# A four-layer convolution kernel: spectral product looped with weights in half-transfers, Fourier transforms as pairs of half-width matmuls, mean-column symmetrisation by even and odd parts

### What is the reference?

```
x = x + conv3x3(_gn(x)) + bias                       # layer 0
x = x + scan_over_columns(_gn(x))                    # layer 1, a gated recurrence over W
x = x + irfft2(low_modes(rfft2(_gn(x)) * w2))        # layer 2, 16 x 16 modes
# layer 3
x_ = jnp.fft.rfftn(_gn(x), s=(64, 64))
y_ = jnp.einsum('oihw,bihw->bohw', kernel, x_)       # one 32 x 32 complex matrix for each of 64 x 33 frequencies
x = x + jnp.fft.irfftn(y_, s=(64, 64)) + bias
```

### What does the change do?

Four things are changed together.

- The large product keeps its first six steps unrolled and runs the other 27 in a hardware loop of three steps. The weight slots go from four of 512 KB to three, each in two halves of 256 KB with semaphores of their own. A half is reloaded when the tiles that read it have been multiplied (`half_mixed`, `mix_done`), and TensorE waits for the second half in the middle of a step.
- The PSUM bank of a step follows its number modulo three from step 5 on, where it was the chunk modulo four.
- The four kinds of transform matmuls are each written as two matmuls of 64 stationary columns that write the two halves of the PSUM partitions.
- The symmetrisation forms sums and differences for frequencies 1 to 31 and writes each pair of mirrored frequencies from them, where it went over 63 or 64 frequencies. Frequencies 0 and 32 are handled by one small addition.

```diff
-        w3_m = [w2_m[:, 1024 * i:1024 + 1024 * i] for i in range(4)]
+        w3_m = [[w2_m[:, 1024 * i + 512 * h:1024 * i + 512 * h + 512] for h in range(2)] for i in range(3)]
...
+        def bank_of(s_):
+            return s_ if s_ < 5 else (s_ + 1) % 3
...
-            ts = t_buf[0:C, :].rearrange("p (k b) -> p k b", b=B // 2)
-            back_ = slice(H - 1, 0, -1)
-            mirror = ALU.add if ri == 0 else ALU.subtract
+            own_sum = t_buf[0:C, :].rearrange("p (k b) -> p k b", b=B // 2)[:, 1:H // 2]
+            low, high, ends = slice(1, H // 2), slice(H - 1, H // 2, -1), slice(0, H, H // 2)
+
+            even, odd = (own_sum, n32[:, low]) if ri == 0 else (n32[:, low], own_sum)
             if k == 0:
-                return add(ts[:, 1:H], y0[:, 1:H], y0[:, back_], mirror)
+                return add(own_sum, y0[:, low], y0[:, high], ALU.add if ri == 0 else ALU.subtract)
             if k == 1:
-                return add(ts[:, 0:1], y0[:, 0:1], y0[:, 0:1], mirror)
+                own = y0 if ri == 0 else n32
+                return add(y0[:, ends], own[:, ends], own[:, ends], ALU.add)
             if k == 2:
-                return add(ts, ts, n32, ALU.subtract if ri == 0 else ALU.add)
+                return add(n32[:, low], n32[:, high], n32[:, low], ALU.subtract if ri == 0 else ALU.add)
             if k == 3:
-                return add(y0[:, 1:H], ts[:, 1:H], n32[:, back_], ALU.add)
-            return add(y0[:, 0:1], ts[:, 0:1], n32[:, 0:1], ALU.add)
+                return add(y0[:, low], even, odd, ALU.add)
+            return add(y0[:, high], even, odd, ALU.subtract)
...
-            for i in range(4):
-                sp.wait_ge(l2_done, i + 1)
-                sp.dma_start(w3_m[i], w3[:, i * 1024:(i + 1) * 1024]).then_inc(w3_in[i], 16)
-            sp.wait_ge(mix_done, 1)
-            sp.dma_start(w3_m[0], w9).then_inc(w3_in[0], 16)
-            with sp.Fori(1, NCHUNK // 4) as q:
-                for i in range(4):
-                    sp.wait_ge(mix_done, q * 4 + (i - 2))
-                    slot = (i + 1) % 4
-                    sp.dma_start(w3_m[slot], w3[:, ds(q * 4096 + i * 1024, 1024)]).then_inc(w3_in[slot], 16)
+            def weights_of(s_, chunk_=None):
+
+
+                for h in range(2):
+                    if isinstance(s_, int) and s_ < 3:
+                        if h == 0:
+                            sp.wait_ge(l2_done, s_ + 1)
+                    else:
+                        sp.wait_ge((half_mixed, mix_done)[h], s_ - 2)
+                    src = w9[:, 512 * h:512 * h + 512] if chunk_ is None else w3[:, ds(chunk_ * 1024 + 512 * h, 512)]
+                    yield src, h
+
+            for s_ in range(6):
+                for src, h in weights_of(s_, None if s_ == 4 else chunk_of(s_)):
+                    sp.dma_start(w3_m[s_ % 3][h], src).then_inc(w3_in[s_ % 3][h], 16)
+            with sp.Fori(0, (STEPS - 6) // 3) as i:
+                for k in range(3):
+                    for src, h in weights_of(i * 3 + (k + 6), i * 3 + (k + 5)):
+                        sp.dma_start(w3_m[k][h], src).then_inc(w3_in[k][h], 16)
...
+            def in_two(out, stationary, moving):
+
+                for o in (slice(0, P // 2), slice(P // 2, P)):
+                    last = mm(out[o], stationary[:, o], moving, start=True, stop=True)
+                return last
+
...
-                        last = mm(psum[:, (c // 3 + 4) % 8, 4 * PADK * (c % 3):4 * PADK * (c % 3) + 4 * PADK],
-                                  bw[:, :, c // 2, c % 2], cm["fw"],
-                                  start=True, stop=True)
+                        last = in_two(psum[:, (c // 3 + 4) % 8, 4 * PADK * (c % 3):4 * PADK * (c % 3) + 4 * PADK],
+                                      bw[:, :, c // 2, c % 2], cm["fw"])
...
-                        last = mm(psum[:, n, 2 * H * b:2 * H * b + 2 * H], bh[:, b, n % 2, 4 * (n // 2):4 * (n // 2) + 4], cm["fh"],
-                                  start=True, stop=True)
+                        k4, e = 4 * (n // 2), n % 2
+                        for i, half in enumerate((slice(k4, k4 + 2), slice(k4 + 2, k4 + 4))):
+                            last = mm(psum[P // 2 * i:P // 2 * (i + 1), n, 2 * H * b:2 * H * b + 2 * H], bh[:, b, e, half],
+                                      cm["fh"], start=True, stop=True)
...
-                wt = weights.rearrange("p (t r o) -> p t r o", r=2, o=C)
+                wt = [w_.rearrange("p (t r o) -> p t r o", r=2, o=C) for w_ in weights]
                 pl = planes.rearrange("p (t m) -> p t m", m=PLANES)
                 for k in range(CHUNK_T // 4):
-
+                    if k == 2 and second is not None:
+                        pe.wait_ge(*second)
...
+                    if k == 1 and second is not None:
+                        last.then_inc(half_mixed, 1)
...
-                pe.wait_ge(w3_in[s_ % 4], 16 * (s_ // 4 + 1))
-                pe.wait_ge(spread_act, 2 * s_ + 2)
-                pe.wait_ge(spread_pool, 2 * s_ + 2)
-                if s_ > 4:
-                    pe.wait_ge(y_moved, s_ - 4)
-                tiles(w3_m[s_ % 4], diag[s_ % 3], 4 if s_ == 4 else chunk_of(s_) % 4, mix_done, s_ >= 4)
-
-            for s_ in range(STEPS):
+                first = isinstance(s_, int) and s_ < 6
+                slot = s_ % 3 if first else k
+                use = s_ // 3 * 16 + 16 if first else i * 16 + 48
+                pe.wait_ge(w3_in[slot][0], use)
+                pe.wait_ge(spread_act, s_ * 2 + 2)
+                pe.wait_ge(spread_pool, s_ * 2 + 2)
+                if not first or s_ == 5:
+                    pe.wait_ge(y_moved, s_ - 3)
+                tiles(w3_m[slot], diag[slot], bank_of(s_) if first else (k + 1) % 3, mix_done, not first or s_ >= 4,
+                      (w3_in[slot][1], use))
+
+            for s_ in range(6):
                 if s_ == 4:
                     pe.wait_ge(stat3, STAT3)
                 mix(s_)
+            with pe.Fori(0, (STEPS - 6) // 3) as i:
+                for k in range(3):
+                    mix(i * 3 + (k + 6), k, i)
...
-                        last = mm(psum[:, n, P * i:P * i + P], kh[:, :, 2 * n + i // 2, i % 2], cm["ih"],
-                                  start=True, stop=True)
+                        last = in_two(psum[:, n, P * i:P * i + P], kh[:, :, 2 * n + i // 2, i % 2], cm["ih"])
...
-                            last = mm(psum[:, n, at_:at_ + 128], kwv[:, x_, n, i], cm["iw"], start=True, stop=True)
+                            last = in_two(psum[:, n, at_:at_ + 128], kwv[:, x_, n, i], cm["iw"])
...
-                v.tensor_copy(chunk(chunk_of(s_)), psum[:, chunk_of(s_) % 4, :]).then_inc(y_moved, 1)
+                v.tensor_copy(chunk(chunk_of(s_)), psum[:, bank_of(s_), :]).then_inc(y_moved, 1)
```

More of the change, by code:

```diff
@@ L203, in program @@
         w2_in = sem("w2_in")
-        w3_in = [sem(f"w3_in{i}") for i in range(4)]
+        w3_in = [[sem(f"w3_in{i}{h}") for h in range(2)] for i in range(3)]
         conv_zeroed, scan_zeroed, pads_zeroed, eps_set = map(sem, ("conv_zeroed", "scan_zeroed", "pads_zeroed", "eps_set"))
@@ L249, in program @@
         scaled_ready, spread_act, spread_pool = sem("scaled_ready"), sem("spread_act"), sem("spread_pool")
-        mix_done, y_moved = sem("mix_done"), sem("y_moved")
+        half_mixed, mix_done, y_moved = sem("half_mixed"), sem("mix_done"), sem("y_moved")
         nyq_moved, sym, sym_pool = sem("nyq_moved"), sem("sym"), sem("sym_pool")
@@ L819, in _, with tiles @@
             over_h(NG - 1, True)
-            def tiles(weights, planes, bank, done, starts=True):
-                wt = weights.rearrange("p (t r o) -> p t r o", r=2, o=C)
+            def tiles(weights, planes, bank, done, starts=True, second=None):
+                wt = [w_.rearrange("p (t r o) -> p t r o", r=2, o=C) for w_ in weights]
                 pl = planes.rearrange("p (t m) -> p t m", m=PLANES)
                 for k in range(CHUNK_T // 4):
+                    if k == 2 and second is not None:
+                        pe.wait_ge(*second)
                     for r, from_, to in ((0, 64, 192), (1, 0, 128)):
@@ L834, in tiles @@
                             t = 4 * k + q
-                            last = mm(o, wt[:, t, r, :], pl[:, t, from_:to], start=starts and k == 0 and r == 0,
-                                      stop=r == 1, skip_group_check=True)
+                            last = mm(o, wt[t // 8][:, t % 8, r, :], pl[:, t, from_:to],
+                                      start=starts and k == 0 and r == 0, stop=r == 1, skip_group_check=True)
+                    if k == 1 and second is not None:
+                        last.then_inc(half_mixed, 1)
                 last.then_inc(done, 1)
@@ L851, in _ @@
                 pe.wait_ge(l2_neg, 3 * (c + 1))
-                tiles(w2_m[:, 1024 * c:1024 * c + 1024], diag[c % 2], c, l2_done)
+                tiles([w2_m[:, 512 * h:512 * h + 512] for h in (2 * c, 2 * c + 1)], diag[c % 2], c, l2_done)
```

(11 more changed lines are left out.)

### Where does the old version spend its time?

How to read it: one execution, slowest core, us unless ns; L and a number is a source line. 1 busy time by engine, 2 the same in 40 slices (tenths; PEclk the granted TensorE clock), 3 DMA queues, 4 the chain that set the end, 5 groups by cost and what they waited for, 6 DMA issues and landing times.

```text
span 592.0 us, 26552 instructions
## 1 busy us (share of the span) xinstructions
PE 535.6 (90%) x10404; PEld 428.3 (72%) x10404; DVE 474.7 (80%) x1270; ACT 392.5 (66%) x832; POOL 300.8 (51%) x424
## 2 busy tenths in 40 slices
PE   3999999599999999999999999988788887999996
PEld 2333333487777777777778999988488776999995
DVE  7778977479899998989898777888877796477876
ACT  3555889767777777777677966775478875556441
POOL 7765654156666666666665212035577799121000
PEclk9999999989999999999999999999999999999999
DMA  6900000011111111111112200001337876003324
GB/s 227 385 7 0 2 2 4 14 39 44 36 44 37 42 41 39 44 36 44 40 40 63 100 2 0 0 1 48 98 114 245 252 227 207 5 1 143 142 123 162
DMA packets 21297, 45.90 MB, mean 78 GB/s; under 512 B 5104, under 2 KB 15600, under 8 KB 20352
## 3 DMA queue, kind: packets, MB, share of 16 engines
q1 hardware_dynamic: 20160, 44.97, 24.2%
q10 hardware_dynamic: 672, 0.15, 0.1%
q0 software_dynamic: 416, 0.07, 0.1%
HBM read 28.53 MB, written 8.39 MB: 62 GB/s over the span
## 4 chain that ended last, share of the span: by engine, by line
PE 43%; DVE 33%; issue 11%; ACT 5%; POOL 3%; DVEq 2%; DMA 1%; SPq 0%; POOLq 0%; ACTq 0%
DVE spec L1333 8%; PE psum L662 8%; PE psum L835 8%; DVE spec L1325 6%; DVE spec L1336 5%; PE psum L777 5%; PE psum L913 5%; PE psum L793 5%; PE psum L929 5%; DVE small L1218 4%; PE psum L902 3%; PE psum L761 2%; POOL work L373 2%; ACT work L299 2%; DVE spec L1328 2%
## 5 line engine op out<-in xcount | busy, mean ns | idle before, releaser
L697 PE MATMUL psum<-spec,matrices 128*32 128x128 f32 x3024 | 110.0, 279 | 14.1 <-ACT spec L1020 7.3
L697 PEld LDWEIGHTS psum<-spec,matrices 128*32 128x32 f32 x3024 | 76.9, 110 | 46.0 <-ACT spec L1020 46.0
L704 PE MATMUL psum<-spec,matrices 128*32 128x128 f32 x3024 | 108.1, 276 | 1.3 <-DMA spec<-work 1.3
L551 POOL TENSOR_TENSOR spec<-spec 64x128 f32<-64x128 f32 x126 | 70.7, 561 | 72.9 <-DVE spec L1336 72.9
L704 PEld LDWEIGHTS psum<-spec,matrices 128*32 128x32 f32 x3024 | 86.1, 111 | 4.2 <-issue 3.9
L662 PE MATMUL psum<-spec,matrices 128*64 128x512 f32 x384 | 85.6, 603 | 1.0 <-ACT spec L954 1.0
L835 PE MATMUL psum<-work 128*32 128x128 f32 x2368 | 70.9, 274 | 14.9 <-issue 9.4
L835 PEld LDWEIGHTS psum<-work 128*32 128x32 f32 x2368 | 64.3, 110 | 21.3 <-issue 20.2
L529 POOL TENSOR_SCALAR spec<-image,small 32x960 f32<-32x960 f32 (+1 forms) x48 | 55.5, 1157 | 33.6 <-PE psum L662 19.7
L545 POOL TENSOR_TENSOR image<-image,spec 128x128 f32 (+1 forms) x128 | 69.4, 542 | 0.0
L373 ACT ACTIVATE work<-work 32x768 f32<-32x768 f32 x66 | 55.7, 843 | 15.7 <-PE psum L835 11.1
(11 more groups left out here) (154 smaller groups left out, 927.1 us busy)
## 6 DMA issues: line engine op xcount, KB each, us to landing
work<-w_dram SPq DMA_DIRECT2D x33, 512.0 KB, 4.4
spec<-work SPq DMA_DIRECT2D x124, 64.0 KB, 1.9
image<-x_dram SPq DMA_DIRECT2D x3, 2048.0 KB, 11.7
out_dram<-image SPq DMA_DIRECT2D x3, 2048.0 KB, 6.3
image<-x_dram SPq DMA_DIRECT2D x4, 512.0 KB, 5.7
work<-w_dram SPq DMA_DIRECT2D x1, 2048.0 KB, 7.7
out_dram<-image SPq DMA_DIRECT2D x4, 512.0 KB, 2.9
kept<-const_dram SPq DMA_DIRECT2D x1, 192.0 KB, 5.4
```

What stands on the lines that cost most here:

```text
L551: nc.gpsimd.tensor_tensor(straddled(h, ROWS_01, 0), *of, ALU.subtract).then_inc(lower_ready[h], 1)
L697: last = mm(psum[QUARTERS[hm], 4 * h + g, 0:HB], sv[:, g, QUARTERS[hm]], moving[hm], start=starts, stop=True)
L704: last = mm(psum[q, 4 * h + g, 0:HB], sv[:, 3 + g, q], e, start=True, stop=stops)
```

### How long did it take before?

| quantity | before |
|---|---|
| median of 3 runs | 592.81 us (592.74 to 593.74) |
| profiled execution: time, span | 593.76 us, 592.0 us |
| mean granted TensorE clock | 0.993 |
| PE busy | 535.6 us (90%) |
| PEld busy (weight loads, overlap PE) | 428.3 us (72%) |
| DVE, ACT, POOL busy | 474.7, 392.5, 300.8 us |
| 322 to 403 us, forward transforms: PE, DVE, ACT, POOL busy of 81.0 us | 77.80, 63.66, 58.58, 15.68 |
| 434 to 472 us, product before the symmetrisation: the same, of 38.22 us | 33.22, 27.58, 34.89, 31.20 |
| 472 to 500 us, product with the symmetrisation: the same, of 28.30 us | 22.14, 23.12, 19.55, 25.46 |
| 514 to 591 us, backward transforms: the same, of 76.50 us | 71.59, 56.53, 36.09, 7.20 |

### Did it help?

The kernel now needs 1.8% less time.

The changed kernel takes 582.62 us (median of four runs, 581.52 to 583.71) where the kernel before took 593.22 us beside it: a ratio of 0.9822, 95% interval 0.9804 to 0.9840. The profiled execution has a span of 581.9 us against 592.0.

The account below looks back on a forecast made before the run. TensorE was taken to bound both transform stretches, and GpSimd to pace the product's ten symmetrised steps. Transforms 7, loop 3 and symmetrisation 2 sum to 12 us gained, giving 581 us, range 576.5 to 588.

Parts of the forecast that it names:

- The total: Whole kernel: 12 us gained, to 581 us, range 576.5 to 588, with chance 0.90 of ending faster.
- the three mechanisms: Cheaper transform rounds in pairs (7 us), fewer instruction gaps in the looped product (3 us), shorter GpSimd additions (2 us).
- The reading of the gaps as instruction supply: Large product: TensorE's 9.4 us idle in "issue", about every second unrolled step, is instruction supply, which a three-step loop should end.
- only part of the 9.4 us would come back: Large product: only about 3 us return, since ScalarE and GpSimd spreads take 1.69 and 1.67 us a step against TensorE's 1.76.
- The symmetrisation: Ten GpSimd-paced product steps: three additions of about 1.26 us become four of about half, 2.6 us less, 2 counted.
- the transforms': 7 us: Both transform stretches: pairs of 64 columns save about 7 ns on each of 1024 rounds, 7 us, nearly all on the path.
- a fixed cost of changing a full-width weight tile: Transforms: the 8 ns between 118 ns an instruction and the product's 110 ns a round, mostly saved by pairs.
- The danger named: Product weights: lead shrinks to two and a half steps; halves landing only after 7 us would give 602 us; slower 0.07.

### Why was the prediction right about the time, and where its terms were off?

**The total.** A gain of 12 us to 581 us was forecast, and the kernel takes 582.62 us, 10.6 us less than its neighbour. Of the three mechanisms, the two in the product were as named; that of the transforms was wrong in part. The terms were off in both directions: the transforms gave 4.9 us instead of 7, the product 6.1 instead of 5. That these errors partly cancelled is luck.

**Main cause.** The gain has two parts. In the large product TensorE no longer stops for instructions every second step, and GpSimd has less to add in the ten steps that it paces: 74.97 us became 68.84. With the loop and the shorter symmetrisation both undone it was 75.11 us again. In the transforms, pairs of 64 stationary columns ran closer together than single tiles of 128: with full-width matmuls put back, the two stretches took 85.23 and 83.07 us again instead of 83.66 and 79.66, and the whole kernel 586.84 us.

**The reading of the gaps as instruction supply was borne out.** Before, TensorE stood idle for 9.4 us of the product in "issue", in pieces of 0.3 to 1.4 us about every two steps. Two steps are 256 weight loads and matmuls, and the instruction queue moved 16 packets of 16 KB during the product, one for every two steps. Looped, it moved 4, and the idle time was 2.1 us. With the product unrolled again it moved 16, the idle time was 8.1 us, and the kernel took 586.28 us. By the Trainium skill ("Runtime: NRT & Kernel Launch", Instruction fetch mechanics), instructions are refilled in blocks of 16 KiB, 256 instructions. The trace agrees, at 16 KB a packet. The same section says that the cost of crossing such a boundary is mostly hidden; here it was not, with 9.4 us of idle TensorE in 33 steps, where a step without a gap takes about 1.8 us for its 128 instructions.

**That only part of the 9.4 us would come back was right.** The forecast was 3 us for the loop and 2 for the symmetrisation, since ScalarE and GpSimd follow closely behind. Undoing the loop alone cost 2.6 us of product time and undoing the symmetrisation alone 2.15. With the product unrolled TensorE was idle for 8.1 us in "issue" and for 1.3 us until GpSimd or ScalarE had spread its operands; with the loop it was 2.1 and 5.2 us (1.1 us of each wait for the spreads lie just ahead of the first step). So most of what the loop freed became waiting for the spreads. Undone together, the two cost 1.4 us more of product time than the sum of each alone, as if gaps and additions hid partly behind each other. This is not shown: two pairs of kernels with the same product code differed by 0.9 and 1.0 us in it, and by the times of the whole kernels, each against the kernel before, the two cost 3.4 and 1.7 us alone and 5.5 us together, which leaves 0.4 us.

**The symmetrisation** was forecast right in mechanism and size. GpSimd's additions fell from about 1.26 us to 0.71, and six of these steps from 16.82 to 14.86 us, by just the busy time that GpSimd lost. It is still busy for 92% of them, and its spreads hold TensorE up for 3.0 us there.

**The term that was mis-sized is the transforms': 7 us, from 7 ns on each of 1,024 rounds, measured 4.9.** Two steps failed. First, the saving was taken for a fixed cost of changing a full-width weight tile, the same for every round; the length of a piece in the chain of waits, 7.81 us for 64 rounds of 136 columns, had suggested 122 ns a round. Inside the blocks a round at full width takes 117.7 ns with 128 moving columns and 117.8 with 136. In pairs it takes 109.2 and 115.9 ns. So the saving is 8.5 ns on 768 rounds, 6.5 us, and 1.9 ns on 256 rounds, 0.5 us. The sum is again 7.0 us, but by luck: one saving is larger and the other far smaller than the 7 ns assumed. Why a round at full width takes the same time for both was not tested. Second, what happens between the blocks was put at nothing. The transposes stayed at full width and now stand between pairs: a block of 32 took 3.64 us instead of 3.49 forward and 3.81 instead of 3.60 backward, three times each, 1.1 us in all. At the ends of the pairs' own blocks more is lost: 14.13 us for 128 rounds that make 13.98. And after the forward transforms TensorE waits for ScalarE for 1.13 us instead of 0.88. The longer transposes and this wait make 1.35 of the 2.1 us between 7.0 and the 4.9 measured; the rest fits the ends of the blocks, which were not added up one by one. By the Trainium skill ("TensorEngine Tiling (Array Packing)", Tiling Modes, Key Properties), changing the tiling mode drains TensorE. The trace agrees in direction, with the longer transposes; that the drain is the cause was not tested.

**The danger named did not come.** The lead of the weights did shrink to two and a half steps, but half-loads of 256 KB landed in 3.5 us instead of the 4.4 us of whole ones, and no wait of TensorE in the product ended in a weight load. Nor did the halves gain anything by themselves: with only the loop and the symmetrisation undone, the product took 75.11 us in halves against 74.97 in whole loads. A loop with whole loads was not run.

### What carries over to other kernels?

Idle time in "issue" that recurs after the same number of instructions is worth counting against the packets of the instruction queue; if they match, loop the code, and expect only what the next engine's pace leaves. Before a difference of a few nanoseconds is multiplied by a thousand rounds, take it from starts inside a block of matmuls, for each number of moving columns, and not from the length of a piece; then count what is lost between the blocks.

### What did the runs show of the hardware that was not expected?

Rounds with 128 stationary columns took 117.7 ns for 128 moving columns and 117.8 for 136; in pairs of 64 stationary columns they took 109.2 and 115.9 ns. Full-width transposes between such pairs took 0.15 to 0.21 us longer for 32 of them. A loop body of 384 weight loads and matmuls ran nine times without new instruction packets after its first pass (4 packets in the product, where unrolled code took 16).
